# Memory and router stages of a two-layer decoder: products in 16-bit halves, sequences overlapped in slots

**Profiler page.** The page is one execution under the profiler, slowest core; times in us unless marked ns, Lnnn a source line. Parts: engine busy times, 40 slices in busy tenths (PEclk is TensorE's granted clock), DMA queues, the critical chain, the costliest instruction groups (busy, mean ns, idle before and its releaser), DMA issues. The chain is left out here.

```text
span 3415.4 us, 70174 instructions
## 1 busy us (share of the span) xinstructions
PE 2982.3 (87%) x21444; PEld 2070.7 (61%) x21444; DVE 2308.5 (68%) x6987; ACT 1761.5 (52%) x4098; POOL 1678.3 (49%) x1378
## 2 busy tenths in 40 slices
PE   7689989989989989889899899596899899699795
PEld 6546747647647657657557557463566666566584
DVE  4487687687687687687687687466888888533203
ACT  5355545555555455455455455342776677522243
POOL 0056666566576576576566566202655556322100
PEclk9889999999999999999999999897999999899997
DMA  1216616516526526436336336303344444334311
GB/s 41 93 71 102 111 35 105 101 48 99 92 54 99 91 59 100 82 66 99 74 72 98 66 63 100 78 23 98 78 79 81 82 81 85 95 119 136 115 44 43
DMA packets 774217, 278.13 MB, mean 81 GB/s; under 512 B 715824, under 2 KB 765496, under 8 KB 772284
## 3 DMA queue, kind: packets, MB, share of 16 engines
q1 hardware_dynamic: 773822, 273.37, 40.3%
HBM read 82.36 MB, written 12.58 MB: 28 GB/s over the span
## 5 line engine op out<-in xcount | busy, mean ns | idle before, releaser
L1042 DVE CUSTOM_DVE_ANT_0 cross_sc_sb<-ps,cross_mask_sb 128x512 f32<-128x512 f32 (+1 forms) x1024 | 575.6, 572 | 155.8 <-PE ps L810 135.0
L966 ACT ACTIVATE cross_sc_sb<-cross_sc_sb,cross_nmx_sb 128x1024 f32<-128x1024 f32 (+1 forms) x512 | 493.8, 964 | 318.3 <-DVE cross_nmx_sb L1049 318.3
L856 PE MATMUL ps<-cross_pT_sb,cross_v_hi_sb 128*128 128x256 f16 (+1 forms) x3328 | 598.2, 273 | 20.6 <-DVE cross_pT_sb L1110 16.6
L856 PE MATMUL ps<-cross_pT_sb,cross_v_lo_sb 128*128 128x256 f16 (+1 forms) x1664 | 453.2, 272 | 0.0
L856 PEld LDWEIGHTS ps<-cross_pT_sb,cross_v_hi_sb 128*128 128x128 f16 (+1 forms) x3328 | 313.1, 100 | 122.5 <-DVE cross_pT_sb L1110 24.4
L810 PE MATMUL ps<-cross_kT_hi_sb,cross_qT_hi_sb 128*128 128x512 f16 (+1 forms) x1024 | 344.6, 337 | 10.9 <-DVE cross_mx_sb L1042 10.8
L1110 DVE TENSOR_TENSOR cross_pT_sb<-ps,cross_pT_sb 128x512 f16<-128x512 f32 (+1 forms) x512 | 249.3, 487 | 149.2 <-ACT cross_pT_sb L992 149.1
L810 PE MATMUL ps<-cross_kT_lo_sb,cross_qT_hi_sb 128*128 128x512 f16 (+1 forms) x1024 | 345.7, 338 | 0.0
L810 PE MATMUL ps<-cross_kT_hi_sb,cross_qT_lo_sb 128*128 128x512 f16 (+1 forms) x1024 | 342.8, 336 | 0.0
L746 POOL CAST cross_bq_sb<-cross_sc_sb 128x1024 f16<-128x1024 f32 x256 | 265.3, 1036 | 149.3 <-ACT cross_sc_sb L966 149.3
L992 ACT CAST cross_pT_sb<-ps 128x512 f16<-128x512 f32 (+1 forms) x512 | 212.7, 415 | 174.8 <-PE ps L829 174.6
(11 more groups left out here) (373 smaller groups left out, 7448.7 us busy)
## 6 DMA issues: line engine op xcount, KB each, us to landing
cross_ctxT_sb<-ctxT SPq DMA_DIRECT2D x8, 1601.0 KB, 7.4
memory_ctxT_sb<-ctxT SPq DMA_DIRECT2D x8, 1601.0 KB
memory_ctx_sb<-ctx SPq DMA_DIRECT2D x8, 1536.0 KB
cross_bq_sb<-x_bq SPq DMA_DIRECT2D x8, 1024.0 KB, 4.6
cross_pT_sb<-cross_bq_sb SPq DMA_TRANSPOSE x344, 3.1
rows<-gla_xo_sb SPq DMA_DIRECT2D x8, 256.0 KB, 2.1
cross_xb_sb<-rows SPq DMA_DIRECT2D x8, 256.0 KB, 2.6
rows<-cross_xo_sb SPq DMA_DIRECT2D x8, 256.0 KB, 2.4
```

What stands on the lines that cost most here:

```text
L856: last = pe.matmul(bank(OB[m % 2])[:, 0:2 * P], v[vv][0:rows[e], e, g * HD:(g + 1) * HD], pT(m % 2, pp, e)[0:rows[e]].rearrange("p g s -> ...
L966: ins = act.activation(piece, piece, ACT.Exp, bias=nmx[:, n % 3:n % 3 + 1], accum_out=sums[:, n, part:part + 1])
L1042: dve.tensor_tensor_reduce(sc[n % 3][:, e0:e0 + w], bank(SB[x % 3])[:, 0:w], mask[:, st, e0:e0 + w], 1.0, -3.0e38, ALU.add, ALU.max, mx[:, ...
```

**Old kernel.**

- time, median of 3 runs: 3421.14 us (3410.43 to 3421.74)
- the profiled execution: 3417.12 us, span 3415.4 us
- mean granted TensorE clock: 0.954 of full speed
- busy share of the span: PE 87%, DVE 68%, ACT 52%, POOL 49%
- 3000 to 3225 us (memory stage), clock: 1.00
- first load of the router stage issued: 3232.92 us
- first TensorE instruction of the router stage: 3243.53 us
- 3250 to 3275 us: PE, ACT, DVE, POOL busy: 24.23, 11.40, 0.87, 0.00 of 25 us
- 3100 to 3125 us: PE, ACT, DVE, POOL busy: 22.45, 7.24, 9.96, 5.79 of 25 us

**Computes.**

```python
# memory: ctx (8, 1601, 256) is key and value at once
scores = einsum('bsd,bmd->bsm', x, ctx) / sqrt(256)
scores = where(mask[:, None, :], scores, -1e30)
out    = where(any(mask), einsum('bsm,bmd->bsd', softmax(scores), ctx), 0)

# routed MLP: E = 8 experts in name, K = 2, CAP = 64, all with the same w1, w2
logits = x @ router_w.T                  # (2048, 8)
top_p, top_i = top_k(softmax(logits), 2)
pos    = rank of each (choice, row) within its expert, counted over all rows
h      = gelu(x @ w1.T + b1) @ w2.T + b2 # 256 -> 1024 -> 256, the same for every expert
out    = h * sum over kept choices (pos < CAP) of top_p
```

**Patch.** Both functions are rewritten. Each f32 product becomes three products of float16 halves (high x high, high x low, low x high), summed in PSUM. The halves are made in two steps: ScalarE writes the high one (a conversion), and the low one is the difference: for keys and values of the memory stage on GpSimd, for the turned x, the turned probabilities and all of the router stage on VectorE. Probabilities are scaled by 2^15 and the router's weights by 64 to keep the low halves in float16's range.

The memory stage is unrolled and runs in slots, four to a tile of 128 rows: in slot q TensorE turns a quarter of one tile's probabilities, forms a chunk of scores of a later tile and mixes a quarter of an earlier one. Keys, values, mask and probabilities have two buffers, x and scores three. The row maximum is carried from chunk to chunk and the reciprocal is taken on GpSimd.

The router stage is one block. All sequences are turned and their logits formed first; the hidden layer then runs by pairs of sequences (512 columns), and the second layer of a pair runs between the hidden products of the next. Ranks are worked out meanwhile, and each sequence's rows are weighed, normalised and stored once its products are there. The last step of the normalisation moves from ScalarE to VectorE.

```diff
@@ -1536,153 +1536,364 @@
...
+    PASSES = ((0, 0), (0, 1), (1, 0))
+    PSCALE = 2.0 ** 15
...
+    FIRST, LAST = -SLOTS, SLOTS * NH + 14
...
+            def keys_lo(i, j):
+                e0, w = chunks[j]
+                pool.wait_ge(c_hi, NC * i + j + 1)
+                for dc in range(DC):
+                    last = pool.tensor_tensor(c_p[i % 2][1][:, dc, e0:e0 + w], c_in[i % 2][:, dc, e0:e0 + w],
+                                              c_p[i % 2][0][:, dc, e0:e0 + w], ALU.subtract)
+                last.then_inc(c_ready, 1)
...
+            def values_lo(i, j):
+                e0, e1 = pieces[j]
+                m = slot_rows(j)
+                pool.wait_ge(v_hi, SLOTS * i + j + 1)
+                for e in range(e0, e1, 2):
+                    x = slice(e, min(e + 2, e1))
+                    last = pool.tensor_tensor(v_p[i % 2][1][0:m, x, :], v_in[i % 2][0:m, x, :],
+                                              v_p[i % 2][0][0:m, x, :], ALU.subtract)
+                last.then_inc(v_ready, 1)
...
+            def weight(n):
+                x = slice(n % 2, n % 2 + 1)
+                if n >= 2:
+                    pool.wait_ge(s.z_made, n - 1)
+                pool.wait_ge(exp_done, n + 1)
+                pool.tensor_scalar(any_[:, x], nm[:, n % 3, NC - 1:NC], 1e30, 1.0 / PSCALE, ALU.is_lt, ALU.mult)\
+                    .then_inc(any_made, 1)
+                pool.tensor_tensor(rec[:, x], sums[:, x], neg_one[:], ALU.pow).then_inc(rec_made, 1)
+                pool.wait_ge(any_made, n + 1)
+                pool.wait_ge(rec_made, n + 1)
+                pool.tensor_tensor(rs[:, x], any_[:, x], rec[:, x], ALU.mult).then_inc(rs_made, 1)
...
+            for q in range(FIRST, LAST):
+                i, r = divmod(q, ST * SLOTS)
+                if r == 0 and 0 <= i < B - 1:
+                    slots(i + 1)
+                if 0 <= q < SLOTS:
+                    values_lo(0, q)
+                if unit_slot(q - 1):
+                    n, j = unit_slot(q - 1)
+                    if n // ST + 1 < B:
+                        if n % ST == 0:
+                            keys_lo(n // ST + 1, j)
+                        else:
+                            values_lo(n // ST + 1, j)
+                if q >= 2 and q % SLOTS == 2 and q // SLOTS < NH:
+                    weight(q // SLOTS)
+                if r == 6 and i >= 1 and i - 1 < B:
+                    s.norm_pool(pool, i - 1)
 
...
+            def scores(n, c):
+                i, st = divmod(n, ST)
+                e0, w = chunks[c]
+                if st == 0:
+                    if c == 0:
+                        pe.wait_ge(t_lo, index["x", i] + 1)
+                    pe.wait_ge(c_ready, NC * i + c + 1)
+                if n >= 1:
+                    pe.wait_ge(sc_read, NC * (n - 1) + c + 1)
+                for dc in range(DC):
+                    for lp, rp in PASSES:
+                        last = pe.matmul(ps[:, c, 0:w], xT_p[i % 2][lp][:, dc, st * P:(st + 1) * P],
+                                         c_p[i % 2][rp][:, dc, e0:e0 + w], start=dc + lp + rp == 0,
+                                         stop=dc == DC - 1 and lp == 1)
+                last.then_inc(sc_ps, 1)
...
+            def mix(n, j):
+                i, st = divmod(n, ST)
+                pe.wait_ge(t_lo, index[n, j] + 1)
+                pe.wait_ge(v_ready, SLOTS * i + j + 1)
+                if n >= 2 and j == 0:
+                    pe.wait_ge(s.z_made, n - 1)
+                for e in range(*pieces[j]):
+                    for lp, rp in PASSES:
+                        last = pe.matmul(ps[:, OB[st], 0:D], pT[n % 2][lp][0:rows[e], e, :],
+                                         v_p[i % 2][rp][0:rows[e], e, :], start=e + lp + rp == 0,
+                                         stop=e == ET - 1 and lp == 1)
+                if j == SLOTS - 1:
                     last.then_inc(o_ps, 1)
...
+            turn_x(0)
+            for q in range(FIRST, LAST):
+                if new_x(q) is not None:
+                    turn_x(new_x(q))
+                if unit_slot(q - 2):
+                    turn(*unit_slot(q - 2))
+                if unit_slot(q + SLOTS):
+                    scores(*unit_slot(q + SLOTS))
+                if unit_slot(q - 4):
+                    mix(*unit_slot(q - 4))
...
+            def exp(n):
+                act.wait_ge(sc_read, NC * (n + 1))
+                if n >= 2:
+                    act.wait_ge(rs_made, n - 1)
+                act.activation(sc[n % 3][:], sc[n % 3][:], ACT.Exp, bias=nm[:, n % 3, NC - 1:NC], scale=-1.0,
+                               accum_out=sums[:, n % 2:n % 2 + 1]).then_inc(exp_done, 1)
...
+            def probs_hi(n, j):
+                x = index[n, j]
+                e0, e1 = pieces[j]
+                m = slot_rows(j)
+                act.wait_ge(t_ps, x + 1)
+                if n >= 2 and j == 0:
+                    act.wait_ge(o_ps, n - 1)
+                act.activation(pT[n % 2][0][0:m, e0:e1, :].rearrange("p e s -> p (e s)"),
+                               t_bank(x)[0:m, 0:(e1 - e0) * P], ACT.Copy, scale=PSCALE).then_inc(t_hi, 1)
...
+            def probs_lo(n, j):
+                x = index[n, j]
+                e0, e1 = pieces[j]
+                m = slot_rows(j)
+                dve.wait_ge(t_hi, x + 1)
+                dve.scalar_tensor_tensor(pT[n % 2][1][0:m, e0:e1, :].rearrange("p e s -> p (e s)"),
+                                         t_bank(x)[0:m, 0:(e1 - e0) * P], PSCALE,
+                                         pT[n % 2][0][0:m, e0:e1, :].rearrange("p e s -> p (e s)"), ALU.mult,
+                                         ALU.subtract).then_inc(t_lo, 1)
...
@@ -2255,65 +2466,79 @@
...
+            rows_in(0)
+            sp.dma_start(rw[:], router.rearrange("(c p) n -> p c n", p=P)).then_inc(small_loaded, 16)
+            for i in range(1, B):
+                rows_in(i)
+            sp.dma_start(b1_s[:], b1).then_inc(small_loaded, 16)
+            sp.dma_start(b2_s[:], b2.partition_broadcast(P)).then_inc(small_loaded, 16)
+            for h, f in enumerate(halves):
+                sp.dma_start(w1_in[:, :, f], w1.rearrange("(c p) n -> p c n", p=P)[:, :, f]).then_inc(w1_loaded[h], 16)
...
+            def logits(i):
+                pe.wait_ge(xT_f_ready, i + 1)
                 for st in range(ST):
+                    n = i * ST + st
                     for dc in range(DC):
-                        last = pe.matmul(ps[:, LB, st * E:(st + 1) * E], s.xT[:, dc, st * P:(st + 1) * P],
+                        last = pe.matmul(ps[:, LB, n * E:(n + 1) * E], xT_f[i % 3][:, dc, st * P:(st + 1) * P],
                                          rw[:, dc, :], start=dc == 0, stop=dc == DC - 1)
                 last.then_inc(lg_ps, 1)
...
+            def hidden(p, f):
+                q = FC * p + f
+                if p == 0 and f % (FC // 2) == 0:
+                    pe.wait_ge(w1_ready, f // (FC // 2) + 1)
+                if q >= HBANKS:
+                    pe.wait_ge(hT_hi, q - HBANKS + 1)
+                for dc in range(DC):
+                    for lp, rp in PASSES:
+                        last = pe.matmul(h_bank(q), w1_p[lp][:, dc, f * P:(f + 1) * P], xT_p[p][rp][:, dc, :],
+                                         start=dc + lp + rp == 0, stop=dc == DC - 1 and lp == 1)
+                last.then_inc(h_ps, 1)
...
+            def down(p, x):
+                t, part = divmod(x, 2)
+                n = PT * p + t
+                if part == 0 and p >= 1:
+                    pe.wait_ge(z_ready, PT * (p - 1) + t + 1)
+                for f in range(FC // 2 * part, FC // 2 * (part + 1)):
+                    if t == 0:
+                        pe.wait_ge(hT_lo, FC * p + f + 1)
+                    for lp, rp in PASSES:
+                        last = pe.matmul(y_bank(n), hT_p[p % 2][lp][:, f, t * P:(t + 1) * P], w2_p[rp][:, f, :],
+                                         start=f + lp + rp == 0, stop=f == FC - 1 and lp == 1)
+                if part == 1:
+                    last.then_inc(y_ps, 1)
...
+            for i in range(B):
+                turn(i)
+                if i == 1:
+                    pe.wait_ge(small_loaded, 16 * 3)
+                if i >= 1:
+                    logits(i - 1)
+            logits(B - 1)
+            pe.wait_ge(const_ready, 1)
+            pe.wait_ge(xT_lo, B)
+            for q in range(QS + FC):
+                p, f = divmod(q, FC)
+                if p < PAIRS:
+                    hidden(p, f)
+                if q == FC:
+                    ranks()
+                    pe.wait_ge(w2_ready, 1)
+                if p >= 1:
+                    down(p - 1, f)
 
...
+            def gelu(q):
+                p, f = divmod(q, FC)
+                act.wait_ge(h_ps, q + 1)
+                if q >= RING:
+                    act.wait_ge(hT_lo, q - RING + 1)
```

(179 more changed lines are left out.)

418 lines of the change are left out of this document (237 added, 181 removed).

**Predicted.** GpSimd was to set the memory stage's period, 7 x 24.2 + 20.6 = 190 us against 236 (gain 46), and the router stage to fall from 182.5 to 128 us (gain 54): 3421 becomes about 3320 us, range 3285 to 3355.

**Effect.** Run time went down by 3.1%.

The changed kernel takes 3309.29 us (median of 4 runs, 3303.42 to 3312.17) against 3419.6 us of the kernel before: ratio 0.9687, 95% interval 0.9669 to 0.9704, so about 107 us or 3.1% faster. The profiled execution took 3306.42 us; its span is 3304.7 us. The forecast was 3320 us, range 3285 to 3355.

What follows compares the result with a forecast made beforehand.

Steps and rivals of the forecast that it cites:

- TensorE bounds the old memory stage: Memory stage before: a sequence takes 29.5 us, bounded by TensorE; an f32 product's 256 columns cost 0.45 us.
- three 16-bit passes cost about three quarters of an f32 product: TensorE products: starts estimated 0.11 us apart, so three passes cost about 0.33 us against 0.45 us.
- 20.6 us of TensorE's work per sequence: New memory stage: about 8.4 us of scores, 8.4 of mixing and 3.8 of transposes on TensorE.
- GpSimd's work of 24.2 us sets the new period: New memory stage: low halves 14 to 15 us, mask 5.63, small operations about 3.5; sets the period for seven sequences.
- let TensorE's waits go: New memory stage: TensorE's waits for exponentials and copies go, since units now overlap.
- a conflict of the two engines: GpSimd could be slowed further by busier VectorE, or be a little faster than its rows: 20 us either way.
- Fill and drain of the memory stage unchanged: Memory stage: time at its start and end stays as before; stage 190 us against 236, gain 46 us.
- The router stage falls from 182.5 to 128 us: Router stage: loads, turning and logits, products, last sequence's ranking and rows, and gaps sum to 128 us; gain 54 us.
- products with their ends: Router stage: hidden and down products take 82 us of TensorE time instead of 110, with some 2 at the ends.
- the tail of ranks and rows: Router stage: ranking and rows run beside the products, leaving about 9 us for the last sequence, against 38 in series.
- Half clock in both stages would have made the kernel slower: TensorE's granted clock halves in both stages: 41 us a sequence, about 3560 us; slower by over 0.5% had chance 0.02.
- router products: Router stage in the half-clock case: 206 us of products on TensorE.

**Why the forecast of 3320 us held, and which step of it was wrong.**

**The main cause.** Of the 110 us between the two traces, about 71 come from the rewrite without its 16-bit halves, above all the new order of the work, and about 39 from the halves. With f32 products in the new order the memory stage takes 221.6 us (261.1 before, 209.3 with the halves) and the router stage 150.5 us (182.5 before, 124.0 with the halves): 39.5 + 32.0 us without the halves, 12.3 + 26.5 us with them. In the router stage the tail behind the last product fell from 38 to 7 us. The 12.3 us of the memory stage are what a stall of TensorE left of the halves there: with VectorE's last normalising step moved to ScalarE, which removes the stall, the stage takes 193.0 us. The 39.5 us are not order alone: the rewrite also has new buffers and a quicker form of GpSimd's mask operation. With the old form put back the memory stage took 217.3 us instead of 209.3. The halves in the old order were not tried, so the split holds for this order of taking them.

**TensorE bounds the old memory stage, and three 16-bit passes cost about three quarters of an f32 product: right.** The forecast worked out 20.6 us of TensorE's work per sequence. With the stall removed a sequence takes 20.70 us at full clock; in f32 in the same order 25.71 us.

**GpSimd's work of 24.2 us sets the new period: wrong, though the period came out near it.** This is the step that failed, and it had two parts. The first was a size: GpSimd's mask operation was carried over at 5.63 us, but in the changed kernel the same 128x1601 conversion from bytes is written as multiply-and-add and takes 1.57 us; written as subtract-and-multiply again, it takes 5.6 to 5.7 us again. So GpSimd works about 19.1 us a sequence, not 24.2, and is idle for a fifth of the period of 23.84 us. The second was a wait that the forecast put at nothing when it let TensorE's waits go. VectorE's last step of the normalisation meets GpSimd's subtractions and takes 2.40 us instead of 0.74; the low halves of the probabilities queue behind it on VectorE; TensorE stands 2.00 us, and then runs at half clock for about 3.5 us, which costs half of that more, some 1.75 us, an estimate. Together with TensorE's own work, 20.15 us (the 20.70 us of a sequence without the stall less a wait of 0.55 us in it), that makes 23.9 us, against 23.84 measured. Moved to ScalarE, the step leaves TensorE waits of 0.6 us at most: the period falls from 23.84 to 20.70 us and the kernel to 3291.5 us. That edit takes the step off VectorE altogether; the lengthening alone was not taken away in any run. The forecast did name a conflict of the two engines, but as GpSimd slowed by VectorE; what cost time was VectorE held up by GpSimd.

At the size that the forecast gave it, GpSimd's work would have been a bound. With the step on ScalarE and the slow mask form put back, GpSimd was busy 23.3 of 24 us and the period was 23.94 us. With the slow form alone, the stall still there, it was busy 23.2 of 24 us and the period stayed at 23.8 us. So the forecast's 24.2 us and the measured 23.84 us met by chance: one operation was put 4.1 us too high, the other terms about 1 us, and a stall was missing from the sum. Without the stall the forecast would have been 3.5 us a sequence too long.

The Trainium skill, SBUF — State Buffer, section "Who interferes with whom", has the rule: VectorE and GpSimd share one pair of SBUF ports; a VectorE instruction in a two-port mode, or with two SBUF inputs while GpSimd reads SBUF, contends with GpSimd for it, and the one that issues second waits for the whole of the other's instruction. The traces agree: GpSimd's subtractions start at 3081.67 us and VectorE's step at 3081.74; the `tensor_scalar` took 1.2 us beside subtractions of 1.16 us and 0.37 us where GpSimd was idle; the form with two SBUF inputs took 1.3 us in its place; the low halves of the probabilities, with one operand in PSUM and one in SBUF, stayed at 0.68 us; and on ScalarE the same step took 0.59 us an operation beside GpSimd. Transfers are not the cause: with the memory stage's products in f32 GpSimd has no subtractions, transfers still run, and all 16 of these operations took 0.40 to 0.41 us.

**Fill and drain of the memory stage unchanged: slightly off.** Before, 261.1 - 8 x 29.5 = 25 us lie outside the periods; after, 209.3 - 7 x 23.84 - 20.7 = 22 us.

**The router stage falls from 182.5 to 128 us: right, at 124.0 us.** The terms, forecast and measured: loads until the logits begin 13 and 10.8 us (3180.75 to 3191.58); turning and logits 19 and 18.3 (to 3209.88); gaps 3 and 0.3 (the wait for the low halves of the first weights); products with their ends 84 and 87.5 (3210.2 to 3297.7), the first of them at half clock up to 3215 us; the tail of ranks and rows 9 and 7 us, against 38 before. Ranking did run wholly beside the products: the weights that it yields are ready at 3231.3 us. The products in f32 make the stage 26.5 us longer; the forecast's 110 against 82 us had it at 28.

**Half clock in both stages would have made the kernel slower: it did not come to pass, but a small piece did.** The granted clock fell once per sequence in the memory stage (mean 0.93 of the stretches) and was at 0.50 at the start of the router stage, from 3180 to 3212 us, as in the kernel before (0.50 from 3232 to 3250 us). From 3216 us to the last product it was at 1.00. The forecast priced this danger at about 3560 us, with 206 us of "router products" in it; that number is twice the 103 us of products, turning and logits together, as twice the products alone would be 164 us.

**What to carry to other kernels.**

Add up what each engine has to do per period, but then look for an in-order queue in which one engine's work stands behind an operation that another engine can hold up: here two small operations that took 2.40 instead of 0.74 us, on an engine that was busy 62%, cost 3.1 us of a 24 us period, while the halves had a gain of 1.9 us left beside them. A sum of work that meets the measured period is no proof; adding 4.1 us of work to the supposed bound (period unchanged) and moving the supposed wait away (20.7 us) together were. One bound can hide right behind another: the same 4.1 us cost 3.2 us a sequence once the wait was gone. And when a rewrite alters the form of an instruction, its old duration does not carry over.

**What the runs showed of the hardware.**

- GpSimd's `tensor_scalar` from 128x1601 bytes to f32 took 5.62 to 5.69 us as (subtract 1, multiply) and 1.53 to 1.71 us as (multiply, add), over all runs. Which property of the form it hangs on was not tried.
- In the changed kernel a stop of TensorE of 2.00 us was followed by about 3.5 us with 512-column 16-bit products 0.43 us apart instead of 0.22; stops of up to 0.6 us were followed by no such stretch. But with the normalisation on ScalarE and the slow mask form, stops of 1.91 us, once per sequence, left the clock at 1.00 (from 3010 to 3170 us), with products 0.22 us apart behind them. What decides between the two is open.
- VectorE's small 128x2 `tensor_scalar` on the variances is held up beside GpSimd too: 0.76 us (median in the changed kernel) instead of 0.17 us where GpSimd has no subtractions. TensorE shows no wait behind it.
